# Hat rows and first bias rows of the score operands loaded later in the fill of the cross stage

### What does this kernel compute?

```python
kv_in = _layernorm(encoder_output, gamma, beta)      # 32 x 1500 x 128
k = kv_in @ Wqkv[D_MODEL:2 * D_MODEL].T
q, k = _rope(q, ...), _rope(k, ...)                  # 16 heads of 8
scores = jnp.einsum('bhqd,bhkd->bhqk', q, k) * SCALE
scores = scores + _temporal_bias(L_q, L_kv)[None, None, :, :]
attn = jax.nn.softmax(scores, axis=-1)
```

### Which lines change?

The loop that issues the hat rows and the loop that issues the first bias rows are put into a function, which SyncE calls at the beginning of period -1 instead of ahead of all periods. The transfers are the same in number, size and order among themselves.

```diff
--- before.py
+++ after.py
@@ -867,10 +867,6 @@
         @block.sync
         def _(sp):
 
-            for b in range(2):
-                for g in range(NG):
-                    sp.dma_start(stack[96:97 + 2 * HAT, b, g, :].bitcast(F32), hat_dram).then_inc(hat_put, 16)
-
             def bias(n, c):
 
                 row = 32 * (c // BQ)
@@ -878,9 +874,14 @@
                              node_dram[row:row + 2 * HAT, (c % BQ) * HQ:(c % BQ + 1) * HQ])\
                   .then_inc(bias_got[n % 2][c % QC], 16)
 
-            for n in range(2):
-                for c in range(QC):
-                    bias(n, c)
+            def first_rows():
+
+                for b in range(2):
+                    for g in range(NG):
+                        sp.dma_start(stack[96:97 + 2 * HAT, b, g, :].bitcast(F32), hat_dram).then_inc(hat_put, 16)
+                for n in range(2):
+                    for c in range(QC):
+                        bias(n, c)
 
             def next_context(i, n, r):
 
@@ -916,6 +917,8 @@
                 sp.dma_start(o_dram[pair(i, n)], o_sb[:]).then_inc(o_put, 16)
 
             def period(i, p):
+                if isinstance(i, int) and p == -1:
+                    first_rows()
                 for c in range(NC):
                     if live(i, p) and (c + QC < NC or live(i, p + 2)):
                         sp.wait_ge(s_made, NC * seq(i, p) + c + 1)
```

### Where does the old version spend its time?

The page is one execution under the profiler, slowest core; times in us unless marked ns, Lnnn a source line. Parts: engine busy times, 40 slices in busy tenths (PEclk is TensorE's granted clock), DMA queues, the critical chain, the costliest instruction groups (busy, mean ns, idle before and its releaser), DMA issues. The chain is left out here.

```text
span 1176.3 us, 32140 instructions
## 1 busy us (share of the span) xinstructions
PE 972.0 (83%) x11004; PEld 707.0 (60%) x11004; DVE 801.3 (68%) x1919; ACT 764.8 (65%) x1272; POOL 772.8 (66%) x686
## 2 busy tenths in 40 slices
PE   6985479999999999999999999999999996630580
PEld 4544246677777776777776677777777774530360
DVE  6554387888888888788888878888888650660024
ACT  5543247778888877888887778878877764220334
POOL 6532387888877878888787888878888740107250
PEclk8786599999999999999999999999999999955695
DMA  6101545676666666666666666666666663901214
GB/s 212 55 17 35 105 109 148 164 185 180 169 177 170 165 159 180 174 175 177 166 169 157 177 173 181 173 166 171 158 170 159 152 164 120 310 1 37 42 32 101
DMA packets 85960, 168.54 MB, mean 143 GB/s; under 512 B 25706, under 2 KB 49690, under 8 KB 85400
## 3 DMA queue, kind: packets, MB, share of 16 engines
q1 hardware_dynamic: 83672, 164.67, 53.9%
q0 software_dynamic: 1664, 2.31, 0.7%
q10 hardware_dynamic: 576, 0.92, 0.2%
HBM read 80.50 MB, written 13.95 MB: 80 GB/s over the span
## 5 line engine op out<-in xcount | busy, mean ns | idle before, releaser
L1112 DVE TENSOR_REDUCE b_mx<-psum 128x1 f32<-128x500 f32 x672 | 427.3, 671 | 121.7 <-PE psum L1017 114.9
L1072 ACT ACTIVATE b_prob<-psum 125x896 f32<-125x896 f32 x384 | 352.1, 918 | 112.6 <-PE psum L967 111.8
L1017 PE MATMUL psum<-b_khi,b_qmax 128*128 128x500 f32 x672 | 246.6, 420 | 37.2 <-DVE b_mx L1112 31.1
L967 PE MATMUL psum<-b_qstack,b_stack 123*125 123x224 f32 x1536 | 261.0, 292 | 5.1 <-ACT b_prob L1072 1.5
L967 PEld LDWEIGHTS psum<-b_qstack,b_stack 123*125 123x125 f32 x1536 | 199.5, 188 | 45.5 <-issue 36.5
L1179 POOL TENSOR_TENSOR b_kt<-b_kt,tab 128x500 f32<-128x500 f32 x96 | 120.4, 1254 | 120.0 <-DVE b_kt L1120 120.0
L950 PEld LDWEIGHTS psum<-b_prob,cross_vx 125*32 125x32 f32 x6144 | 141.1, 110 | 86.8 <-issue 80.1
L950 PE MATMUL psum<-b_prob,cross_vx 125*32 125x112 f32 x6144 | 188.4, 263 | 1.5 <-ACT b_o L1055 0.9
L200 ACT ACTIVATE xin<-xin,ctx_shift,ctx_rstd 125x128 f32<-125x128 f32 x384 | 170.1, 488 | 28.5 <-POOL ctx_shift L192 28.5
L1172 POOL TENSOR_TENSOR b_qstack<-b_qs,ct 96x896 fp32r<-96x896 f32 x96 | 159.8, 1679 | 0.0
L1017 PEld LDWEIGHTS psum<-b_khi,b_qmax 128*128 128x128 f32 x672 | 112.5, 192 | 72.5 <-DVE b_mx L1112 67.3
(11 more groups left out here) (190 smaller groups left out, 987.7 us busy)
## 6 DMA issues: line engine op xcount, KB each, us to landing
b_stack<-b_khi SPq DMA_DIRECT2D x256, 187.5 KB, 3.1
b_qstack<-bias_nodes SPq DMA_DIRECT2D x384, 91.0 KB
xin<-ctx_in SPq DMA_DIRECT2D x96, 256.0 KB, 3.5
b_stack<-b_klo SPq DMA_DIRECT2D x128, 187.5 KB, 3.5
c_w<-w SPq DMA_DIRECT2D x2, 2048.0 KB, 11.9
o_sums<-b_o SPq DMA_DIRECT2D x16, 224.0 KB, 3.0
c_o<-o_sums SPq DMA_DIRECT2D x4, 896.0 KB, 7.8
b_qs<-xq_split SPq DMA_DIRECT2D x96, 28.0 KB, 1.9
```

Source lines behind the costliest of these rows:

```text
L967: mm = pe.matmul(psum[0:CH, 2 * (c % 2) + g // 2, GC * (g % 2):GC * (g % 2 + 1)], stack[0:97 + 2 * HAT, n % 2, g, c * CH:(c + 1) * CH], qs ...
L1017: pe.matmul(psum[:, BK + (seq(0, n) * NU + j) % 2, 0:KB], qmax[:, n % 2, :, :].rearrange("p h q -> p (h q)")[:, 128 * m:128 * (m + 1)], kh ...
L1072: act.activation(prob[:, c % 4, :].rearrange("p (a c) -> p a c", a=2), psum[0:CH, 2 * (c % 2):2 * (c % 2) + 2, 0:HALF], ACT.Exp).then_inc( ...
L1112: dve.tensor_reduce(mx[:, m, r:r + 1], psum[:, BK + (seq(0, n) * NU + j) % 2, 0:KB], AX.X, ALU.max)\
```

### What were the times without the change?

| what | value |
| --- | --- |
| time, median of 3 | 1176.86 us (1171.98 to 1177.06) |
| the profiled execution's own time | 1178.07 us |
| its span | 1176.3 us |
| mean granted TensorE clock | 0.91 |
| TensorE busy | 972.0 us (83%) |
| VectorE / ScalarE / GpSimd busy | 801.3 / 764.8 / 772.8 us |

### Did it help?

New time over old: 0.9955, so close to no change.

| | before | after |
| --- | --- | --- |
| median of 20 runs | 1179.27 us (1171.98 to 1184.55) | 1173.45 us (1168.91 to 1180.05) |
| ratio of after to before | | 0.9955, 95% interval 0.9939 to 0.9970 |
| the profiled execution's own time | 1178.07 us | 1179.55 us |
| its span | 1176.3 us | 1177.7 us |
| mean granted TensorE clock | 0.91 | 0.907 |

By the ratio the change takes off 5.3 us (3.5 to 7.2). The profiled execution after is one of the long ones, longer than the one before; so spans can't be set against each other, but stretches within them can.

The account below looks back on a forecast made before the run. The prediction took program-order handoffs between TensorE and VectorE to hold the fill, and TensorE to bound the steady periods. Wait 5.1 plus clock 0.4 gave 5.5 us: 1176.9 - 5.5 = 1171.4 us, range 1167.5 to 1175.5.

Parts of the forecast that it names:

- The wait is the gain, one for one: Fill of the cross stage: VectorE's 5.10 us wait for the context of sequence 2, with TensorE stopped behind it, goes.
- The cause of the late landing: SyncE's queue: the context of sequence 2 sits behind the bulk, slowest piece 13.7 us to land against a median of 3.7.
- The moved rows cost nothing at their new place: Hat and bias rows, issued at about 130 us, arrive by 145 us, before first scores at 176.55 or 171.4.
- The gain is kept through the steady periods: Steady periods after the fill: bound by TensorE, so an earlier first score is kept to the end.
- The term that failed is the clock: TensorE's clock in the fill: may rise earlier relative to the work, saving 0 to 1 us, counted as 0.4.
- The way to no gain: Last context piece shares DMA engines with the moved rows, lands near 141 us, leaving 1176.9 us; no separate chance given.

### Why was the prediction right, and what in it was not?

The main cause of the 5.3 us (3.5 to 7.2) gained is a wait of VectorE that the change takes away. In the fill of the cross stage, VectorE has to take statistics of the context of sequence 2 between two reductions of the key maxima, and TensorE waits for the second of them. Before, 1.86 MB of hat and bias rows stood on SyncE's queue ahead of that context; its three pieces took 10.7 to 13.7 us to land, VectorE stood idle for 5.10 us in one trace and 5.3 in another, and TensorE stood 5.38 us behind it in the first. With the change the slowest of the three takes 2.7 us, and the wait is nil.

- **The wait is the gain, one for one.** Forecast: 5.1 us off the fill. With the transfers left as before, and only VectorE's statistics of that context put behind seven more reductions and a key rotation, the kernel took 1174.29 us, ratio 0.9957 (0.9933 to 0.9982), the gain of the change itself; the slowest piece still took 13.7 us. With the hat rows loaded twice the wait was 15.77 us and the fill 66.53. The five fills without a wait lie at 50.15 to 50.56 us; fill less wait is 49.8, 50.9 and 50.8 us in the three with one. The mean of the two fills before, 55.53, less the mean of the two after, 50.44, is 5.1 us. The fill is the time from TensorE's first transposition of the cross stage to its first scores.
- **The cause of the late landing.** Forecast: the context sits behind the bulk. With the hat rows alone ahead its slowest piece took 9.4 us, with the bias rows alone 3.2, with both 13.7, with none 2.7. The Trainium skill, "DMA: Bandwidth & Descriptors", section "Queues, rings and completion order", says that each DMA engine works through the descriptors of its ring in their order; these landings agree with it. Each of the two sets alone fits into the time until VectorE asks; only both together don't. I saw before the prediction that the whole was too long, not that either part would have been short enough.
- **The moved rows cost nothing at their new place.** Forecast: they land far ahead of the first scores. They were issued from 131.48 to 137.25 us; the DMA share was 0.59 between 140 and 145 us and 0.22 in the next five microseconds, and the first scores came at 175.12 without a wait for them.
- **The gain is kept through the steady periods.** Forecast: they are bound by TensorE, so an earlier first score is kept to the end. From the first store of the sums to the fourteenth it took 671.2 to 671.6 us in all eight traces (two of each kernel, and one of each of the four with one thing altered), whatever the fill had been. In the page before, TensorE stands at 9 tenths from the seventh slice to the thirty-third (176 to 970 us), each end a slice earlier than I had read it. Ahead of the steady periods a few tenths are in doubt: from the start of the fill to the first store it took 117.64 and 117.58 us before, 113.57 and 111.92 after, on the mean 4.9 us less.
- **The term that failed is the clock.** It was put at 0.4 us for matmuls no longer run slow, on the thought that the clock may rise earlier relative to the work. In the two traces of before the rise came about 26 us after the start of the fill, and about 6 us after VectorE's first statistics of the context. In the two of after it came about 29.5 and about 20 us after the start, and 15 and 5 us after those statistics; the fills were 50.55 and 50.32 us. So the moment of the rise differs between executions of one kernel by almost 10 us, it comes earlier relative to the work in one trace and later in the other, and it moves the fill by a few tenths. The fill less the wait is 50.3 us on the mean of the two before and 50.4 on the mean of the two after: the term measured about nothing, and these few traces neither show nor exclude 0.4 us. The Trainium skill, "TensorE: Matmul & The Clock Gate", section "Part 1: The HAM clock gate", also says that for one kernel the number of slow matmuls at the start differs between runs; the two traces agree, for the start of a stage.
- **The predicted 1171.4 us stood on a low base.** Three runs of before gave 1176.86 us; 20 give 1179.27. The difference was forecast as 5.5 us and came out as 5.3; the time is 2.05 us above the forecast.
- **The way to no gain** was that the last piece would share the DMA engines with the moved rows and land near 141 us. It didn't: none of the three pieces took over 2.7 us.

The spread of single executions is as large as the effect, and it comes from elsewhere: the start of the fill lies between 121.67 and 125.03 us, the way from the first scores to the expert stage between 819.80 and 823.31, the rest between 177.47 and 179.45. The first profiled execution after lost 2.9, 1.45 and 1.4 us there against the one before, which is how its span came out 1.4 us longer in spite of a fill 4.33 us shorter.

The stretch from the first scores to the expert stage is on average 0.7 us longer in the five traces without the wait than in the three with it. Most of that goes with one more fall of the granted clock, to 0.50 for about 3 us shortly after the first scores. Five traces have it and three don't; of the kernel before, the first trace has it and the second doesn't:

```profile
178.00:190.00 12.00, 10.24 (x100) 6.92 (x98) 8.66 (x18) 7.20 (x13) 10.20 (x11) 0.86 0.58 154
178.00:190.00 12.00, 9.56 (x78) 6.57 (x78) 10.81 (x23) 7.35 (x12) 11.21 (x12) 1.00 0.48 119
```

With this fall, the first store of the sums comes 62.76 us after the first scores in the one trace with the wait and 62.87 to 63.07 in the four without it; without the fall it comes after 61.36 and 61.40 us in the two with the wait and 61.60 in the one without it. So with the clock alike only about 0.2 us of the 0.7 is left. The change has the fall in one of its two traces, as the kernel before has; whether the change makes it more frequent stays open.

### What carries over to other kernels?

On one queue, put a transfer in the order in which its data is asked for, not in that of its being independent: rows needed 50 us later stood ahead of a context needed in 10. Here the wait for a late transfer cost its full length, since VectorE takes its work in program order and other engines waited for the work behind it; and moving the waiting instruction was worth as much as moving the transfer (ratios 0.9957 and 0.9955). Before moving all, see how much may stay: here either set could have stayed ahead. And where single executions scatter by more than the effect, compare a stretch between two fixed instructions over several traces rather than spans.

### What did the runs show of the hardware?

The granted clock can stay at its lower level (0.50, 1.2 GHz) though TensorE is busy most of the time: in the first trace of the changed kernel it was busy for 4.63 of the 5 us from 140 us, then for 4.01 of the 5 us from 145, at 0.50 throughout. It rose to 1.00 (2.4 GHz) at about 154 us, and fell again: in the two windows of 2 us from 157 us it was 0.62 and 0.53.

The transfers move slowly for the DMA time they take when hat rows, bias rows and context pieces are on their way together. A window of the kernel before:

```profile
130.00:135.00 5.00, 2.70 (x4) 1.00 (x4) 2.32 (x6) 1.32 (x4) 2.95 (x3) 0.50 1.03 119
```

A window in which the hat rows are on their way almost alone, in the kernel with only the bias rows ahead:

```profile
134.00:139.00 5.00, 3.24 (x4) 1.00 (x4) 2.18 (x5) 1.97 (x5) 3.57 (x3) 0.50 0.55 176
```

And one of the changed kernel's second trace while the stacked keys are moved:

```profile
155.00:160.00 5.00, 4.74 (x15) 3.20 (x14) 2.23 (x4) 2.25 (x5) 4.69 (x4) 0.60 1.00 263
```

The DMA share is near 1 in the first and the third, at 119 and 263 GB/s, while the hat rows by themselves reach 176 GB/s at a share of 0.55. So it isn't the hat rows as such that are slow; why the mixture is isn't shown by a run. The Trainium skill, "DMA: Bandwidth & Descriptors", section "Why a DMA increments its semaphore by 16 and not by 1", says that such a transfer is spread over the largest number of engines up to 16 that divides its rows. By that the 27 hat rows would go to 9 engines, an estimated share of 9/16 or 0.56, and the 0.55 of the second window agrees; the 26 bias rows would go to 13, which no window here shows by itself.
